# Perceiver, second cross-attention: another order for TensorE's sums, scores, spreads and value products

## The chip, the cores and the metric

The kernel runs on the eight cores of one Trainium2 chip. Each core computes one of the eight batch entries on its own; nothing is exchanged. The time is that of the slowest core on the device, in microseconds (us), and before the change its median is 285.36 us over 2 runs (284.83 to 285.88).

On each core TensorE (PE) multiplies matrices and transposes by a multiplication with the identity, into PSUM banks. VectorE (DVE) and ScalarE (ACT) read PSUM and work elementwise, POOL works on SBUF alone, and SyncE (SP) issues the loads. Each engine works through its instructions in the order of the program and waits on semaphores.

## The reference

The model has two layers of three parts each: cross-attention, self-attention, feed-forward, each added to the 64 latent rows `x`. The change lies in the second layer's cross-attention, in which the 64 latent rows attend to 1024 context rows and to themselves, with 16 heads of 64:

```python
xn, ln = layer_norm(x, g_x, b_x), layer_norm(latents, g_l, b_l)   # x: the context, latents: the 64 rows
q = ln @ Wq
k, v = split(concatenate([xn, ln], axis=1) @ Wkv)                 # 1024 + 64 keys
sim = einsum('bhid,bhjd->bhij', split_heads(q) * 64 ** -0.5, split_heads(k))
attn = softmax(where(mask, sim, max_neg), axis=-1)
out = einsum('bhij,bhjd->bhid', attn, split_heads(v))
return layer_norm(out @ Wout, g_o, b_o)
```

Behind it stand the second self-attention and 32 experts of which eight are chosen for each row; the result is `x`, 64 x 256 for each batch entry.

## The kernel before, in words

**Tiling.** The keys lie in nine tiles of 128: one with the 64 latent rows (tile 0), eight with the context. The 16 heads are worked on in 8 pairs (`PAIRS`); a pair's 2 x 64 queries fill 128 columns. Two pairs make a chunk, and there are four chunks (`CHUNKS`). Pairs 2j and 2j + 1 belong to chunk j.

**One chunk.** TensorE multiplies keys by queries (`scores`, line 1284) in five groups: four of two key tiles each, and one with tile 0 alone. They go round four halves of psA and psB, so a group waits until VectorE has masked the one four places before (`masked`). VectorE adds the mask (line 1139) into the chunk's probability buffer `pr` (two buffers, by turns), then takes the maximum over the nine tiles for each of the two pairs (`top_of`, line 1165). TensorE turns these two maxima (`turn_top`, line 1291), VectorE reduces them to one peak a query (`peak_of`, line 1170), TensorE spreads the peaks over all partitions (`spread`, line 1297), VectorE subtracts them (`shift`, line 1176), and ScalarE takes the exponential (line 251).

**Sums.** The weighted sums are done on the normed context rows themselves and multiplied by the values' weights afterwards. To keep fp32 accuracy in fp32r products, the probabilities are split into a *lead* `ph` (ScalarE, line 258, `weigh_lead`) and a *rest* `pl` = probability - lead (line 264, `weigh_rest`; POOL for pairs 1 to 5, VectorE for pairs 0, 6 and 7), and the rows into `hi` and `lo`. `weigh_sums` makes, for each of nine tiles, the three products lead x hi, lead x lo and rest x hi (lines 74, 75, 76), 27 in all, into psE for even pairs and psF for odd ones. It waits for the rest before its first product.

**What follows a pair's sums.** VectorE inverts the sum of the weights (line 285), ScalarE normalises (line 292, into `un`), TensorE turns the two pairs of a chunk (`weigh_turn`, line 301, into psC), ScalarE copies them (line 1225, into `uT`), TensorE multiplies by the values' weights (`weigh_values`, line 311, into psC again), and ScalarE copies the result (line 320, into `headT`). Since the turn and the values use the same bank, the turn waits for the copy of the values of the chunk before.

**What sets the order.** All orders are written by hand, one list an engine. `cross1_tensor` has the order of TensorE, in a loop `for j in range(1, CHUNKS + 1)`; I call its passes rounds 1 to 4. Round j works on the scores of chunk j, the sums of pairs 2j - 3 and 2j - 2, and the turn and values of pairs 2j - 4 and 2j - 3. Rounds 1 to 3 have scores; round 4 has none. Behind the loop stand pair 7's sums and the last part (turns, values, output projection). `cross1_scalar`, `cross1_vector` and `cross1_pool` have the other engines' orders: in each round ScalarE does exponential and lead of both pairs of chunk j - 1, normalises pair 2j - 3, copies the turned pairs, normalises pair 2j - 2, and copies the values of pairs 2j - 4 and 2j - 3. These three functions are not changed.

`keep_clock` puts filler matmuls with the identity (line 114) where TensorE would stand still. The same lines 74 to 76 also make the keys of the context (`keys1_make`), whose last part stands in round 1.

Of the kernel before, what the change touches and what calls it, by code (L numbers as in the profile page):

```python
# [24 lines left out]
CORES, N, S, D = 8, 64, 1024, 256  # L25
KD = D // P
KT = S // P
K9 = KT + 1
H, DH = 16, 64
INNER = H * DH  # L30
PAIRS = INNER // P
# [33 lines left out]
def need(engine, sem, value):  # L65

    if value > 0:
        engine.wait_ge(sem, value)


def three(pe, out, left, right, start, stop):

    (lh, ll), (rh, rl) = left, right
    pe.matmul(out, lh, rh, start=start, stop=False)  # L74
    pe.matmul(out, lh, rl, start=False, stop=False)  # L75
    return pe.matmul(out, ll, rh, start=False, stop=stop)  # L76
# [191 lines left out]
def weigh_sums(pe, k, w, e, tiles=None):  # L268
    tiles = range(w.tiles) if tiles is None else tiles
    e += w.before  # L270
    if tiles.start == 0:
        pe.wait_ge(w.rested, e + 1)
        need(pe, w.normed, e - 1)
    for t in tiles:
        last = three(pe, w.banks[e % 2][:, 0:D + 2], (w.ph[e % 2][:, t, :], w.pl[e % 2][:, t, :]),
                     (k.hi[:, w.first + t, :], k.lo[:, w.first + t, :]), t == 0, t == w.tiles - 1)
    if tiles.stop == w.tiles:
        last.then_inc(w.summed, 1)


def weigh_invert(v, k, w, e):
# [23 lines left out]
def weigh_values(pe, k, w, wv, first, count, to):  # L305
    pe.wait_ge(w.copied, w.before + first + count)
    need(pe, w.valued_copied, w.before + first)
    for c in range(count):
        p = first + c
        for d in range(KD):  # L310
            last = pe.matmul(to[:, c * P:(c + 1) * P], wv[:, d, p * P:(p + 1) * P], k.uT[p % 2][:, d, :],
                             start=(d == 0), stop=(d == KD - 1))
    last.then_inc(w.valued, count)
# [767 lines left out]
CHUNKS = PAIRS // 2  # L1081
TILE_GROUPS = [(t, t + 1) for t in range(1, K9, 2)] + [(0,)]
GROUPS9 = len(TILE_GROUPS)
SCORE_BANKS = 4
LAST_SCORES_AFTER = 4
TOP_AFTER = 5


def cross1_pool(pool, k):
# [163 lines left out]
def cross1_tensor(pe, k):  # L1253
    c, q, w = k.c1, k.q1, k.c1.w
    keys1_make(pe, k, UNITS_AT_NORM)
    keep_clock(pe, k, k.psF, AT_NORM)
    norm_turn(pe, k, q.n, k.y, k.psC)
    query_project_tensor(pe, k, q, "wq1")

    pe.wait_ge(c.latents_lo, 2)  # L1260
    for half in range(2):
        part = slice(half * HALF, half * HALF + HALF)
        for d in range(KD):
            last = three(pe, k.psA[:, part], (k.hiT[:, d, 0:P], k.loT[:, d, 0:P]), (k.c0.wkh[:, d, part], k.c0.wkl[:, d, part]),
                         d == 0, d == KD - 1)
    last.then_inc(c.latents_made, 1)
    query_turn_tensor(pe, k, q)
    pe.wait_ge(c.latents_copied, 1)
    for p in range(PAIRS):
        last = pe.transpose(k.psF[:, p * N:(p + 1) * N], c.latent_rows[:, p * P:(p + 1) * P], k.ident[0:N, 0:N])  # L1270
    last.then_inc(c.latents_turned, 1)
    pe.wait_ge(q.blocks, q.nth)

    def scores(j, groups):
        for g in groups:
            n = j * GROUPS9 + g
            need(pe, c.masked, n - SCORE_BANKS + 1)
            if g == 0:
                pe.wait_ge(k.p1.taken, 4 * (j + 1) if j < 2 else KEY_UNITS)
            for u, t in enumerate(TILE_GROUPS[g]):  # L1280
                for e in range(2):
                    p = 2 * j + e
                    keys = c.latent_keys[:, p, :] if t == 0 else k.keys1[p][:, (t - 1) * P:t * P]
                    last = pe.matmul(cross1_score(k, n)[:, u, e * P:(e + 1) * P], keys, k.qd[:, p, :], start=True, stop=True)  # L1284
            last.then_inc(c.scored, 1)

    def turn_top(j):
        pe.wait_ge(c.topped, 2 * (j + 1))
        need(pe, c.shifted, 2 * j)
        for e in range(2):  # L1290
            last = pe.transpose(k.psD[:, e * P:(e + 1) * P], c.top[:, e * P:(e + 1) * P], k.ident[:, :])
        last.then_inc(c.topT, 1)

    def spread(j):
        pe.wait_ge(c.peaked, j + 1)
        for e in range(2):
            last = pe.transpose(k.psD[:, QQ + e * P:QQ + (e + 1) * P], c.peak[:, e:e + 1].to_broadcast([P, P]), k.ident[:, :])
        last.then_inc(c.spread, 1)

    k.stream.wait(pe, "wv1")  # L1300
    wv = k.stream.at("wv1", KD)
    scores(0, range(SCORE_BANKS))
    pe.wait_ge(c.latents_keyed, 1)
    scores(0, range(SCORE_BANKS, GROUPS9))
    keys1_make(pe, k, 2)
    turn_top(0)
    keep_clock(pe, k, k.psF, 3)
    spread(0)
    pe.wait_ge(k.p1.rows_lo, 1)
    for j in range(1, CHUNKS + 1):  # L1310

        first, ended = 2 * j - 2, 2 * j - 4
        if j < CHUNKS:
            scores(j, range(SCORE_BANKS))
        if j >= 2:
            weigh_sums(pe, k, w, ended + 1, range(0, LAST_SCORES_AFTER))
        if j < CHUNKS:
            scores(j, range(SCORE_BANKS, GROUPS9))
        if j >= 2:
            weigh_sums(pe, k, w, ended + 1, range(LAST_SCORES_AFTER, K9))  # L1320
        weigh_sums(pe, k, w, first, range(0, TOP_AFTER) if j > 1 else range(K9))
        if j == 1:
            keys1_make(pe, k, 1)
        if j < CHUNKS:
            turn_top(j)
        if j >= 2:
            pe.wait_ge(w.valued_copied, w.before + ended)
            weigh_turn(pe, k, w, ended, 2)
        if j > 1:
            weigh_sums(pe, k, w, first, range(TOP_AFTER, K9))  # L1330
        if j < CHUNKS:
            spread(j)
        if j >= 2:
            weigh_values(pe, k, w, wv, ended, 2, k.psC)
    weigh_sums(pe, k, w, PAIRS - 1, range(0, TOP_AFTER))
    pe.wait_ge(w.valued_copied, w.before + PAIRS - 2)
    weigh_turn(pe, k, w, PAIRS - 2, 1)
    weigh_sums(pe, k, w, PAIRS - 1, range(TOP_AFTER, K9))

    pe.wait_ge(c.shifted, 2 * CHUNKS)  # L1340
    weigh_values(pe, k, w, wv, PAIRS - 2, 1, k.psD)
    k.stream.wait(pe, "wo1")
    wo = k.stream.at("wo1", PAIRS)
    over_slices(pe, k.psA, k.headT, wo, PAIRS, range(PAIRS - 2))
    weigh_turn(pe, k, w, PAIRS - 1, 1)
    pe.wait_ge(w.valued_copied, w.before + PAIRS - 1)
    over_slices(pe, k.psA, k.headT, wo, PAIRS, range(PAIRS - 2, PAIRS - 1))
    weigh_values(pe, k, w, wv, PAIRS - 1, 1, k.psD)
    keep_clock(pe, k, k.psB, 3)
    pe.wait_ge(w.valued_copied, w.before + PAIRS)  # L1350
    over_slices(pe, k.psA, k.headT, wo, PAIRS, range(PAIRS - 1, PAIRS)).then_inc(c.done, 1)
# [575 lines left out]
```

## Time and profile before

| what | us |
|---|---|
| median of the runs before | 285.36 (284.83 to 285.88) |
| profiled execution, its own time | 285.95 |
| its span on the slowest core (core 2) | 284.1 |
| spans of all eight cores | 281.3 to 284.1 |
| TensorE busy | 255.5 (90%) |
| weight loads (PEld) busy | 202.8 (71%) |
| VectorE, ScalarE, POOL busy | 169.6 (60%), 121.4 (43%), 61.2 (22%) |
| chain that ended last, by engine | PE 61%, DVE 25%, issue 6%, ACT 4%, DMA 2% |

A span runs from a core's first to its last instruction. In a timeline, a row has the start, the duration, the engine, the line, the operation with output and inputs, and the count of merged instructions. In square brackets stands how long the engine was idle before the row, and which instruction ended that. An fp32 matmul appears as two records in the trace, so a score group of four matmuls is eight records; fp32r products and transposes are one record each. The granted clock (PEclk) is TensorE's, 1.00 being 2.4 GHz. The second cross-attention's chunks lie between 162 and 230 us of the span.

### The profile page before, as it was taken

Reading aid. Unit: us, or ns where it says so; the run is one execution under the profiler, and the core shown is the slowest. Engines: PE = TensorE matmul, PEld = TensorE weight load, DVE = VectorE, ACT = ScalarE, POOL = GpSimd, SP = SyncE. Lnnn points to the kernel's source line nnn. Section 1 sums busy time; section 2 is a strip of 40 time slices with the busy share of each in tenths; the row PEclk is TensorE's granted clock in tenths of the full one; section 3 lists DMA queues with packets and bytes.
Section 4 is the critical chain, followed back from the end, with each engine's and each line's share of the span. In section 5 each row is a group of like instructions: output and inputs, shape, how many; then the busy total and the mean of one; then the engine's idle time right before and its main releaser. Section 6 shows DMA issues by size and latency. Waiting matters only on the chain.

```text
span 284.1 us, 5548 instructions; the slowest of 8 cores (281.3 to 284.1 us)
## 1 busy us (share of the span) xinstructions
PE 255.5 (90%) x2266; PEld 202.8 (71%) x2266; DVE 169.6 (60%) x352; ACT 121.4 (43%) x206; POOL 61.2 (22%) x55
## 2 busy tenths in 40 slices
PE   7589999999989898988999888798987999998994
PEld 7476788889977546765557677697977887765551
DVE  2897899877820458552126389897874054475342
ACT  1264435555994457352313227154547332171110
POOL 1005828846151200000340000333330020000000
PEclk9889999999999999999999999999999999999998
DMA  6993798977054993047049600099970099400000
GB/s 97 312 349 101 180 275 238 311 234 225 0 196 137 287 310 153 3 148 280 17 157 288 249 0 2 14 306 316 351 277 0 13 271 317 180 0 2 2 0 10
DMA packets 9626, 46.95 MB, mean 165 GB/s; under 512 B 1536, under 2 KB 1792, under 8 KB 6656
## 3 DMA queue, kind: packets, MB, share of 16 engines
q1 hardware_dynamic: 9600, 46.59, 52.2%
q8 instruction: 18, 0.29, 0.4%
q14 instruction: 8, 0.07, 0.1%
HBM read 42.32 MB, written 0.07 MB: 149 GB/s over the span
## 4 chain that ended last, share of the span: by engine, by line
PE 61%; DVE 25%; issue 6%; ACT 4%; DMA 2%; SPq 0%; DVEq 0%; ACTq 0%
PE psA L1064 5%; PE psE L1578 3%; PE psF L74 3%; PE psF L76 3%; PE psF L75 3%; PE psA L74 2%; PE psE L92 2%; DMA raw<-in_ctx 2%; DVE workspace L1165 2%; DVE workspace L1139 2%; PE psE L83 2%; PE psA L1284 2%; PE psA L1564 2%; PE psA L75 2%; PE psA L76 2%
## 5 line engine op out<-in xcount | busy, mean ns | idle before, releaser
L264 POOL TENSOR_TENSOR pl<-workspace,ph 128x1152 fp32r<-128x1152 f32 x5 | 13.3, 2663 | 50.4 <-ACT ph L258 50.4
L74 PE MATMUL psE<-ctx_hi,ph 128*128 128x258 f32 x68 | 19.9, 293 | 2.8 <-DVE pl L264 2.8
L74 PE MATMUL psF<-ctx_hi,ph 128*128 128x258 f32 x68 | 20.2, 297 | 0.0
L76 PE MATMUL psF<-ctx_hi,pl 128*128 128x258 f32 x68 | 19.3, 283 | 0.0
L75 PE MATMUL psF<-ctx_lo,ph 128*128 128x258 f32 x68 | 19.2, 283 | 0.0
L76 PE MATMUL psE<-ctx_hi,pl 128*128 128x258 f32 x68 | 19.2, 282 | 0.0
L75 PE MATMUL psE<-ctx_lo,ph 128*128 128x258 f32 x68 | 19.2, 282 | 0.0
L74 PEld LDWEIGHTS psE<-ctx_hi,ph 128*128 128x128 f32 x68 | 12.9, 189 | 3.2 <-DVE pl L264 3.2
L251 ACT ACTIVATE turned<-turned 128x1024 f32<-128x1024 f32 x8 | 8.5, 1060 | 13.1 <-DVE turned L483 13.1
L472 DVE TENSOR_TENSOR workspace<-psA,workspace 128x1024 f32<-128x1024 f32 x10 | 11.9, 1219 | 3.0 <-PE psA L76 3.0
L1165 DVE TENSOR_REDUCE workspace<-workspace 128x128 f32<-128x1152 f32 x6 | 13.1, 2201 | 0.1
L75 PEld LDWEIGHTS psF<-ctx_lo,ph 128*128 128x128 f32 x68 | 12.9, 190 | 0.0
L75 PEld LDWEIGHTS psE<-ctx_lo,ph 128*128 128x128 f32 x68 | 12.9, 190 | 0.0
L74 PEld LDWEIGHTS psF<-ctx_hi,ph 128*128 128x128 f32 x68 | 12.9, 190 | 0.0
L76 PEld LDWEIGHTS psF<-ctx_hi,pl 128*128 128x128 f32 x68 | 12.8, 189 | 0.0
L76 PEld LDWEIGHTS psE<-ctx_hi,pl 128*128 128x128 f32 x68 | 12.8, 189 | 0.0
L114 PE MATMUL psE<-ident 128*128 128x128 f32 x64 | 11.2, 353 | 1.5 <-POOL ident L389 1.5
L114 PE MATMUL psA<-ident 128*128 128x128 f32 x100 | 12.5, 279 | 0.0
L114 PEld LDWEIGHTS psA<-ident 128*128 128x128 f32 x100 | 11.6, 192 | 1.1 <-issue 1.1
L264 DVE TENSOR_TENSOR pl<-turned,ph 128x1024 fp32r<-128x1024 f32 x8 | 9.9, 1234 | 3.8 <-ACT ph L258 3.8
L751 POOL TENSOR_TENSOR raw<-raw,ctx_rows 128x256 f32<-128x256 f32 x8 | 9.5, 1186 | 11.6 <-DVE turned L483 11.6
L258 ACT ACTIVATE ph<-workspace 128x1152 fp32r<-128x1152 f32 x8 | 9.3, 1166 | 6.2 <-PE psF L76 5.6
(455 smaller groups left out, 667.7 us busy)
## 6 DMA issues: line engine op xcount, KB each, us to landing
workspace<-workspace SPq DMA_DIRECT2D x32, 128.0 KB, 2.5
turned_e<-in_e SPq DMA_DIRECT2D x3, 768.0 KB, 8.1
probs_e<-in_e SPq DMA_DIRECT2D x3, 768.0 KB, 8.4
rows_e<-in_e SPq DMA_DIRECT2D x3, 768.0 KB, 13.6
slot_b<-in_f_w SPq DMA_DIRECT2D x2, 1024.0 KB, 6.8
probs_h<-in_f_h SPq DMA_DIRECT2D x2, 1024.0 KB, 8.7
rows_h<-in_f_h SPq DMA_DIRECT2D x2, 1024.0 KB, 14.9
weights_e<-in_e SPq DMA_DIRECT2D x2, 768.0 KB, 13.7
```

The lines of the kernel that those rows point to most:

```text
L74: pe.matmul(out, lh, rh, start=start, stop=False)
L75: pe.matmul(out, lh, rl, start=False, stop=False)
L76: return pe.matmul(out, ll, rh, start=False, stop=stop)
L114: pe.matmul(bank[:, 0:P], k.ident[:, :], k.ident[:, :], start=True, stop=True)
L251: a.activation(pr, pr, ACT.Exp).then_inc(w.exped, 1)
L258: a.activation(w.ph[e % 2][:, 0:w.tiles, :], pr, ACT.Copy).then_inc(w.led, 1)
L264: engine.tensor_tensor(w.pl[e % 2][:, 0:w.tiles, :], pr, w.ph[e % 2][:, 0:w.tiles, :].bitcast(F32), ALU.subtract).then_inc(w.rested, 1)
L472: last = v.tensor_tensor(to, k.psA[:, :], by, ALU.mult)
L751: pool.tensor_tensor(k.raw[:, u, :], k.raw[:, u, :], k.ctx_rows[:, 0, :], ALU.mult).then_inc(c.multiplied, 1)
L1064: last = pe.matmul(t.sums[g][N * h:N * h + N, :], t.hT[layer % 2][:, slice_, :], w[:, s, h * F0_GROUP:(h + 1) * F0_GROUP], start=(slice_ = ...
L1165: v.tensor_reduce(c.top[:, cols], c.pr[j % 2][:, :, cols].rearrange("p k q -> p q k"), AX.X, ALU.max).then_inc(c.topped, 1)
L1578: last = pe.matmul(k.psE[N * h:N * h + N, 0:D], t.hT[j % RING][:, N * h:N * h + N], w[:, h, :], start=(j == 0), stop=(j == COUPLES - 1))
```

## The change: another order for TensorE in this stage

Only TensorE's order is changed, in `cross1_tensor`, with one new function:

- The sums of the first pair of a round (pair 2j - 2) are made by `weigh_sums_from_lead`: first the 18 products with the lead, as soon as the lead is written, then a wait for the rest, then the nine products with the rest. All 27 now stand ahead of the turn of the maxima. Before, five tiles stood ahead of it and four behind the turn of the finished pairs.
- The first group of scores of the next chunk stands between the turn and the spread (rounds 1 and 2), so that the next round starts with its second group.
- The values of a round's finished pairs no longer end the round. They stand in the next round, behind the scores of groups 2 to 4.
- In round 4 and behind it, the values of pairs 4 and 5 stand behind the first three tiles of pair 7's sums, and the turn of pair 6 behind the next three.

```diff
@@ -276,6 +276,21 @@
                      (k.hi[:, w.first + t, :], k.lo[:, w.first + t, :]), t == 0, t == w.tiles - 1)
     if tiles.stop == w.tiles:
         last.then_inc(w.summed, 1)
+
+
+def weigh_sums_from_lead(pe, k, w, e):
+
+    e += w.before
+    out, ph, pl = w.banks[e % 2][:, 0:D + 2], w.ph[e % 2], w.pl[e % 2]
+    pe.wait_ge(w.led, e + 1)
+    need(pe, w.normed, e - 1)
+    for t in range(w.tiles):
+        pe.matmul(out, ph[:, t, :], k.hi[:, w.first + t, :], start=(t == 0), stop=False)
+        pe.matmul(out, ph[:, t, :], k.lo[:, w.first + t, :], start=False, stop=False)
+    pe.wait_ge(w.rested, e + 1)
+    for t in range(w.tiles):
+        last = pe.matmul(out, pl[:, t, :], k.hi[:, w.first + t, :], start=False, stop=(t == w.tiles - 1))
+    last.then_inc(w.summed, 1)
 
 
 def weigh_invert(v, k, w, e):
@@ -1083,7 +1098,7 @@
 GROUPS9 = len(TILE_GROUPS)
 SCORE_BANKS = 4
 LAST_SCORES_AFTER = 4
-TOP_AFTER = 5
+VALUES_AFTER, TURN_AFTER = 3, 6
 
 
 def cross1_pool(pool, k):
@@ -1311,14 +1326,16 @@
 
         first, ended = 2 * j - 2, 2 * j - 4
         if j < CHUNKS:
-            scores(j, range(SCORE_BANKS))
+            scores(j, range(min(j - 1, 1), SCORE_BANKS))
+        if j >= 3:
+            weigh_values(pe, k, w, wv, ended - 2, 2, k.psC)
         if j >= 2:
             weigh_sums(pe, k, w, ended + 1, range(0, LAST_SCORES_AFTER))
         if j < CHUNKS:
             scores(j, range(SCORE_BANKS, GROUPS9))
         if j >= 2:
             weigh_sums(pe, k, w, ended + 1, range(LAST_SCORES_AFTER, K9))
-        weigh_sums(pe, k, w, first, range(0, TOP_AFTER) if j > 1 else range(K9))
+        weigh_sums_from_lead(pe, k, w, first)
         if j == 1:
             keys1_make(pe, k, 1)
         if j < CHUNKS:
@@ -1326,16 +1343,16 @@
         if j >= 2:
             pe.wait_ge(w.valued_copied, w.before + ended)
             weigh_turn(pe, k, w, ended, 2)
-        if j > 1:
-            weigh_sums(pe, k, w, first, range(TOP_AFTER, K9))
+        if j < CHUNKS - 1:
+            scores(j + 1, range(1))
         if j < CHUNKS:
             spread(j)
-        if j >= 2:
-            weigh_values(pe, k, w, wv, ended, 2, k.psC)
-    weigh_sums(pe, k, w, PAIRS - 1, range(0, TOP_AFTER))
+    weigh_sums(pe, k, w, PAIRS - 1, range(0, VALUES_AFTER))
+    weigh_values(pe, k, w, wv, PAIRS - 4, 2, k.psC)
+    weigh_sums(pe, k, w, PAIRS - 1, range(VALUES_AFTER, TURN_AFTER))
     pe.wait_ge(w.valued_copied, w.before + PAIRS - 2)
     weigh_turn(pe, k, w, PAIRS - 2, 1)
-    weigh_sums(pe, k, w, PAIRS - 1, range(TOP_AFTER, K9))
+    weigh_sums(pe, k, w, PAIRS - 1, range(TURN_AFTER, K9))
 
     pe.wait_ge(c.shifted, 2 * CHUNKS)
     weigh_values(pe, k, w, wv, PAIRS - 2, 1, k.psD)
```

On TensorE, in round 2, this stood from the turn of the maxima (psD from workspace) to the next round's sums of an odd pair (psF); psC from `un` is the turn of two pairs, psC from `uT` their values, psA and psB from `qd` the scores:

```order
L1291 MATMUL psD<-ident,workspace 128x128 x2
L301 MATMUL psC<-ident,un 128x128 x4
L74 MATMUL psE<-ctx_hi,ph_53 128x258
...
L1297 MATMUL psD<-ident,c_peak 128x128 x2
L311 MATMUL psC<-uT,slot_d 128x128 x4
L1284 MATMUL psB<-qd,raw 128x128 x4
L1284 MATMUL psA<-qd,raw 128x128 x8
L1284 MATMUL psB<-qd,raw 128x128 x4
L74 MATMUL psF<-ctx_hi,ph_54 128x258
```

And this stands there now:

```order
L292 MATMUL psE<-ctx_hi,pl_55 128x258 x9
L1306 MATMUL psD<-ident,workspace 128x128 x2
L316 MATMUL psC<-ident,un 128x128 x4
L1299 MATMUL psB<-qd,raw 128x128 x4
L1312 MATMUL psD<-ident,c_peak 128x128 x2
L1299 MATMUL psA<-qd,raw 128x128 x8
L1299 MATMUL psB<-qd,raw 128x128 x4
L326 MATMUL psC<-uT,slot_d 128x128 x4
L74 MATMUL psF<-ctx_hi,ph_54 128x258
```

The pair's last products (psE) went ahead of the turn, a score group came between turn and spread in their place, and the values went behind the other three groups.

In round 3 nothing but the turn of the pairs is left between turn and spread, and the values of the pairs turned there open round 4:

```order
L292 MATMUL psE<-ctx_hi,pl_55 128x258 x9
L1306 MATMUL psD<-ident,workspace 128x128 x2
L316 MATMUL psC<-ident,un 128x128 x4
L1312 MATMUL psD<-ident,c_peak 128x128 x2
L326 MATMUL psC<-uT,slot_d 128x128 x4
L74 MATMUL psF<-ctx_hi,ph_54 128x258
```

Before, that place had the turn, the pairs' turn, twelve products of the sums, the spread and the values.

## Rows read from the trace of the kernel before

**Rows 1.** Cores view: span and mean granted TensorE clock of three cores.

```profile
core 0: 283.8 us, clock 0.993
...
core 2: 284.1 us, clock 0.990
...
core 4: 281.8 us, clock 1.000
```

**Rows 2.** Timeline of TensorE, core 2, rounds 1 to 3 (columns as above).

```profile
176.82 0.39 PE L74 MATMUL psE<-ctx_hi,ph 128*128 128x258 f32 x1 [1.26 <-DVE pl L264]
...
180.18 0.39 PE L74 MATMUL psF<-ctxT_hi,wk_hi 128*128 128x512 f32 x1
...
182.70 0.44 PE L1291 MATMUL psD<-ident,workspace 128*128 128x128 f32 x2 [1.00 <-DVE workspace L1165]
...
183.65 0.43 PE L1297 MATMUL psD<-ident,c_peak 128*128 128x128 f32 x2 [0.52 <-DVE c_peak L1170]
...
191.21 0.28 PE L74 MATMUL psE<-ctx_hi,ph 128*128 128x258 f32 x1
...
194.53 0.44 PE L1291 MATMUL psD<-ident,workspace 128*128 128x128 f32 x2 [1.38 <-DVE workspace L1165]
...
195.16 0.36 PE L74 MATMUL psE<-ctx_hi,ph 128*128 128x258 f32 x1
...
196.68 0.38 PE L1297 MATMUL psD<-ident,c_peak 128*128 128x128 f32 x2
196.90 1.05 PE L311 MATMUL psC<-uT,slot_d 128*128 128x128 f32 x8
...
198.68 1.95 PE L1284 MATMUL psA<-qd,raw 128*128 128x128 f32 x16
```

**Rows 3.** Timeline of VectorE, core 2: the fifth group of scores masked.

```profile
189.60 0.42 DVE L1139 TENSOR_TENSOR workspace<-psB,c_maskb 128x256 f32<-128x256 f32 x1 [0.47 <-PE psB L1284]
...
203.45 0.42 DVE L1139 TENSOR_TENSOR workspace<-psB,c_maskb 128x256 f32<-128x256 f32 x1 [1.19 <-PE psB L1284]
```

**Rows 4.** Timeline of TensorE, core 2, rounds 3 and 4 and the last part.

```profile
208.36 0.44 PE L1291 MATMUL psD<-ident,workspace 128*128 128x128 f32 x2 [1.33 <-DVE workspace L1165]
...
210.51 0.38 PE L1297 MATMUL psD<-ident,c_peak 128*128 128x128 f32 x2
...
216.54 0.39 PE L74 MATMUL psE<-ctx_hi,ph 128*128 128x258 f32 x1 [1.52 <-DVE pl L264]
...
224.67 0.61 PE L311 MATMUL psD<-uT,slot_d 128*128 128x128 f32 x4
```

**Rows 5.** Timeline of ScalarE, core 2: copies, exponential and lead of round 3.

```profile
195.44 0.66 ACT L1225 ACTIVATE uT<-psC 128x256 f32<-128x256 f32 x2 [2.51 <-PE psC L301]
...
198.57 1.16 ACT L251 ACTIVATE workspace<-workspace 128x1152 f32<-128x1152 f32 x1
199.82 1.16 ACT L258 ACTIVATE ph<-workspace 128x1152 fp32r<-128x1152 f32 x1
```

**Rows 6.** Timeline of POOL, core 2: the rest of pair 4.

```profile
201.06 2.66 POOL L264 TENSOR_TENSOR pl<-workspace,ph 128x1152 fp32r<-128x1152 f32 x1 [5.77 <-ACT ph L258]
```

**Rows 7.** Timelines of TensorE at the kernel's start, cores 0, 2, 7, 7, 4.

```profile
10.38 1.97 PE L601 MATMUL psB<-ident,raw 128*128 128x128 f32 x8 [2.56 <-DVE raw L434]
...
11.78 4.02 PE L114 MATMUL psE<-ident 128*128 128x128 f32 x20
...
9.14 2.40 PE L114 MATMUL psE<-ident 128*128 128x128 f32 x20
13.16 0.76 PE L601 MATMUL psF<-ident,raw 128*128 128x128 f32 x4 [1.62 <-DVE raw L434]
...
13.05 0.76 PE L601 MATMUL psF<-ident,raw 128*128 128x128 f32 x4 [1.71 <-DVE raw L434]
```

**Rows 8.** Windows of cores 0 and 7: busy by engine, clock, DMA share, GB/s.

```profile
11.00:11.50 0.50, 0.50 (x5) 0.50 (x4) 0.50 (x2) 0.00 (x0) 0.00 (x0) 0.50 0.73 262
...
15.00:15.50 0.50, 0.50 (x5) 0.50 (x4) 0.47 (x2) 0.50 (x2) 0.00 (x0) 0.50 1.17 213
```

## The prediction

> **What bounds the kernel now.** The profiled execution took 285.95 us, of which the slowest core's span is 284.1; the two timed runs give a median of 285.36, 0.59 below it. I make the sum against 285.95 and take the 0.59 off at the end. I read the cores first: cores 0 and 2 are the late ones, and core 4 stands for the rest, which are 2 us earlier [rows 1]. Only what happens on cores 0 and 2 reaches the time. Then I read TensorE in order of time through the second cross-attention. A round j handles two pairs of heads: scores, maxima, their turn (L1291), their spread (L1297), and beside these the weighted sums of the two pairs before. TensorE stands still in it before the sums of pair 0 (1.26), before the turn of round 1's maxima (1.00), before its spread (0.52), before the turns of round 2 (1.38) and round 3 (1.33), and before pair 6's sums (1.52) [rows 2, 4]. From 182.70, the turn of round 1, to 224.67, the first value product of the last part, these idles are 0.52 + 1.38 + 1.33 + 1.52 = 4.75 us of 41.97. So the stage is bound by TensorE's own work plus four waits, and the change can win at most about 4.75 there. VectorE is the other half of the loop: it masks the scores, and waits 0.47 and 1.19 us for the fifth group of scores in rounds 2 and 3 [rows 3].
>
> **The change, part by part.** The number of matmuls stays; only their order and their waits move. A pair's sums are 27 matmuls: 176.82 to 180.18 is 3.36 us, or 0.12 each [rows 2]. Values and a group of scores are eight records each, 16 from 196.90 to 198.68, so 0.89 a piece [rows 2].
>
> *Round 1, sums from the lead.* The 18 products with the lead start when the lead is written, not when the rest is, so the 1.26 us wait goes and sums and key products end about 1.3 earlier. Nothing is won here: the turn at 182.70 waits for VectorE's maxima, so the idle before it grows from 1.00 to about 2.3. The first score group of round 2 now stands between turn and spread. The spread was 0.95 after the turn; the group takes 0.89 on top of the turn's 0.27, so the spread comes at 183.86 instead of 183.65: 0.21 lost.
>
> *Round 2.* The shift and masking start 0.21 later, but the other scores are done 0.68 earlier (0.89 less 0.21), so VectorE's wait of 0.47 goes and its maxima come 0.26 earlier: turn at 194.27 (was 194.53). TensorE starts pair 2's sums at 191.21 - 0.68 = 190.53 and all 27 end at 193.8, ahead of the turn; the idle falls from 1.38 to under 0.5. Turn of the maxima and of the finished pair take 0.63 (194.53 to 195.16), the next group of scores 0.89: spread at 195.80 (was 196.68), 0.88 won [rows 2].
>
> *Round 3.* Behind the spread (0.27) follow three groups (2.68) and the values (0.89): pair 3's sums start at 199.64. Before, they stood behind the values and four groups: 196.90 + 5 x 0.89 = 201.35, so 1.7 earlier; I keep 1.6, as the last records of a run overlap the next. The fifth group and the maxima behind it follow, so the turn comes at 206.76 (was 208.36). VectorE, free at 202.26 before, is free at 201.4 and waits less, 0.4 instead of 1.19 [rows 3, 4].
>
> *What queues behind the moved values.* ScalarE works in order, and its copy of the values stands ahead of the next exponential. Before, that came 1.67 after the values' start (198.57 against 196.90) [rows 2, 5]; now the values start at 198.75, so it starts at 200.42, 1.85 later than before. The lead of pair 4 is written 2.41 after that (198.57 to 199.82 + 1.16), at 202.83. TensorE comes to pair 4 at 199.64 + 3.78 (sums of pair 3 and the fifth group) = 203.42: cover 0.6. POOL starts 0.08 later and takes 2.66 for the rest [rows 6], so it is there at 205.57, and TensorE wants it after 18 products, at 205.6: no cover left. I cost this at nothing, but whatever ScalarE or POOL is later here falls straight on the end.
>
> *Rounds 3 and 4, end.* With the sums ahead of the turn, the spread comes 0.95 after it: 207.71 (was 210.51), 2.80 won. The values of pairs 2 and 3 need ScalarE's two copies of the turned pairs, which ended 0.94 after both turns (195.44 + 0.66 against 195.16) [rows 2, 5]: 206.76 + 0.63 + 0.94 = 208.33, an idle of about 0.25. Pair 5's sums run from 209.2 (values' 0.89 behind) to 212.5. Pair 6's lead is there at 208.33 + 1.67 + 2.41 = 212.4; its rest, on VectorE behind pair 5's sums, made the 1.52 wait and so is there by 212.5 + 1.5 = 214.0, before the 18 products end at 214.7. So the wait at 216.54 goes, and these sums start at 212.5 and end at 215.8. Pair 7's lead comes one exponential and one lead (2.4) behind pair 6's, at 214.8, and its rest, by the same 1.4 of VectorE, at 216.2; from 216.24 on stand 27 products in three parts of 1.16, with the values (0.89) and a turn (0.14) between them: 216.24 + 3.48 + 0.89 + 0.14 = 220.75 against 224.67 [rows 4].
>
> Sum: **3.92 us** from the order of the work. It answers to the 4.75 us of idle less what is left: under 0.5, 0.25 and, ahead of pair 7, up to 0.4. What lies behind 224.67 waits for none of it: the loads of the experts' weights are released by the same sums and move with them. Without the next term: 285.95 - 3.92 = 282.03, as a median 281.4.
>
> **The clock.** The idle of round 1, now 2.3 us, is longer than any in this stage before. Idles of 1.33 to 1.52 us stand in the stage three times a core, 24 in all, and the granted clock stayed at 1.00. At the kernel's start core 0 idled 2.56 us and its clock went to 0.50 of full speed (1.2 of 2.4 GHz), and so did core 7's after 1.62; core 4 idled 1.71 and its clock is 1.00 over the whole span [rows 1, 7, 8]. The new idle lies between these; I put the chance of a fall at 0.5 to 0.6 a core, and at 0.75 for at least one of the two late cores. The price: 20 filler matmuls took 4.02 us on core 2 in such a stretch, 2.40 on core 7 outside one, so 1.62 lost [rows 7]. The fall would lie over the scores behind the turn. TensorE has about 0.45 of idle before round 2's turn (194.27 less 193.8), so 1.2 reaches the end. Least: 0, no fall. Most: 1.6, no slack. I take 1.2, as TensorE works without a break there and the fall on either late core counts. Forecast: 3.92 - 1.2 = 2.7, so 283.2 as this execution, **282.6 as the median**.
>
> The Trainium skill, page "TensorE: Matmul & The Clock Gate", section on why this matters for kernels, warns only of idle gaps between bursts that are longer than this one; by it the clock would hold and the first rival's 281.4 would come out. The trace disagrees with it at core 7, whose 1.62 us went before a fall.
>
> **The rivals.**
> 1. *The clock holds* on cores 0 and 2: 281.4. For it: 24 idles of up to 1.52 in this stage and core 4's 1.71. Against: cores 0 and 7 at the start. Chance 0.27.
> 2. *ScalarE and POOL hold the sums.* The exponential of pair 4 comes 1.85 later, and the rest of pair 4 has no cover. If the lead or the rest comes 1.2 us later than in my sum in round 3, and again in round 4, 2.4 of the 3.92 goes and 1.5 is left: 283.9. For it: POOL's 2.66 us exactly reaches the time of need. Against: each later wait here has cover of its own. Chance 0.13.
> 3. *Slower.* The clock falls at round 1's idle and stays at 1.2 GHz: each stretch like core 2's costs 1.62. The gain of 3.92 with the slack of 0.45 is used up from 4.37 / 1.62 = 2.7 stretches on; three cost 4.86, so 0.5 slower: 285.9. For it: the stage stays full of short waits. Against: core 2's mean clock of 0.990 leaves at most 0.01 x 284.1 / 0.5 = 5.7 us at 1.2 GHz in the whole span [rows 1], so its fall before was one short stretch, and here TensorE works on behind it. Chance 0.04.
> 4. *More than the sum.* The last part wins too, because VectorE and ScalarE meet TensorE with less waiting: 279.5. Nothing in the rows gives it. Chance 0.04.
> That the change does not do what it says is excluded by the order of its instructions. The forecast, a fall on a late core, keeps 0.50; 0.02 is left for what I do not see.
>
> **How the numbers follow.** Two runs before lie 0.5 to either side of their median, which I add to each case. The range takes in the forecast (1.2, or 0.8 to 1.6 for the fall: 282.2 to 283.0), the first rival down to 280.9 and the second up to 284.4. A difference of 2% (5.7 us) is about what a measurement of this kernel can tell from no change. Faster by more needs less than 279.65: part of case 4 and what I do not see, 0.04. Slower by more, above 291.1: 0.01. Within: 0.95.
>
> **What would show it.** In the changed trace: the idle before round 1's turn about 2.3, and at the next turns under 0.5; spreads of rounds 2 and 3 earlier by 0.9 and 2.8 against the round 1 turn (less 1.2 if the clock fell); exponential of pair 4 behind the values' copy, 4.6 us after the spread; no wait at pair 6's sums; the granted clock at 0.50 behind round 1's turn on core 0 or 2, or not. I am wrong if new idles on TensorE wait for POOL's rest or ScalarE's lead, if the turns still come after VectorE by over 1 us, or if the gain in the stage is given back behind it.

## The result and the profile after

The changed kernel takes 283.0 us (median of all its runs; 281.1 is the shortest). Against the kernel before, run on the same chip, the ratio is **0.9902, 95% interval 0.9877 to 0.9927**. On the 285.36 of before that is 282.6 (281.9 to 283.3), the number that was forecast. It is under 2%, but the interval excludes no change. A second timing on another occasion gave 0.9872 (0.984 to 0.9904). Ratios, and the means below, use only executions in which neither die was held at a lower clock over the whole span.

The profiled execution after took 281.3 us, its slowest core's span is 279.5. The cores view answers to [rows 1]:

```profile
core 0: 277.6 us, clock 1.000
core 1: 279.5 us, clock 1.000
core 2: 278.4 us, clock 1.000
core 3: 278.9 us, clock 0.990
core 4: 278.7 us, clock 0.990
core 5: 279.4 us, clock 0.994
core 6: 278.9 us, clock 0.994
core 7: 278.5 us, clock 1.000
```

Every core is earlier, and the order has changed: cores 0 and 2, the late ones before, are no longer late, and the slowest, core 1, has a full clock. The page's busy line and its chain of waits show the rest:

```profile
PE 255.0 (91%) x2266; PEld 201.7 (72%) x2266; DVE 171.8 (61%) x352; ACT 121.0 (43%) x206; POOL 60.3 (22%) x55
...
PE 53%; DVE 24%; DMA 9%; issue 7%; ACT 4%; SPq 2%; DVEq 0%; ACTq 0%
```

TensorE is busy for as long as before (255.5), in a span that is 4.6 shorter: idle time went, not work. The 9% of DMA in the chain lies in core 1's first 60 us, ahead of the stage.

The stage on core 1, TensorE's timeline (start, duration, engine, line, operation, count, and in brackets the idle before and what ended it); it answers to [rows 2, 4]:

```profile
181.99 0.44 PE L1306 MATMUL psD<-ident,workspace 128*128 128x128 f32 x2 [2.34 <-DVE workspace L1180]
182.26 1.06 PE L1299 MATMUL psB<-qd,slot_f 128*128 128x128 f32 x8
183.16 0.38 PE L1312 MATMUL psD<-ident,c_peak 128*128 128x128 f32 x2
183.38 1.06 PE L1299 MATMUL psB<-qd,slot_f 128*128 128x128 f32 x8
184.27 1.95 PE L1299 MATMUL psA<-qd,slot_f 128*128 128x128 f32 x16
...
193.52 0.44 PE L1306 MATMUL psD<-ident,workspace 128*128 128x128 f32 x2 [0.37 <-DVE workspace L1180]
...
195.12 0.38 PE L1312 MATMUL psD<-ident,c_peak 128*128 128x128 f32 x2
...
198.02 1.06 PE L326 MATMUL psC<-uT,slot_d 128*128 128x128 f32 x8
...
206.12 0.38 PE L1306 MATMUL psD<-ident,workspace 128*128 128x128 f32 x2
...
207.02 0.43 PE L1312 MATMUL psD<-ident,c_peak 128*128 128x128 f32 x2
207.69 1.16 PE L326 MATMUL psC<-uT,slot_d 128*128 128x128 f32 x8 [0.23 <-ACT uT L1240]
...
211.95 0.38 PE L288 MATMUL psE<-ctx_hi,ph 128*128 128x258 f32 x1
...
220.13 0.61 PE L326 MATMUL psD<-uT,slot_d 128*128 128x128 f32 x4
```

I read it from the turn of round 1. The first value product of the last part comes 38.14 behind it, where it came 41.97 behind it before. The four waits of before (0.52, 1.38, 1.33, 1.52) are gone but for 0.37 ahead of round 2's turn; 0.23 ahead of the values of round 4 is new. Cores 0, 2 and 7 read the same (38.11 to 38.16).

On the other four cores the stretch is 39.38 to 39.45. Core 3 shows why, in its timeline:

```profile
179.96 0.44 PE L1306 MATMUL psD<-ident,workspace 128*128 128x128 f32 x2 [2.33 <-DVE workspace L1180]
...
181.34 1.89 PE L1299 MATMUL psB<-qd,slot_f 128*128 128x128 f32 x8
183.03 2.79 PE L1299 MATMUL psA<-qd,slot_f 128*128 128x128 f32 x16
...
192.76 0.44 PE L1306 MATMUL psD<-ident,workspace 128*128 128x128 f32 x2
```

and in its windows (stretch, its length and TensorE's busy time with count, granted clock, DMA share, GB/s):

```profile
180.00:181.00 1.00, 1.00 (x9) 1.00 1.00 418
181.00:182.00 1.00, 1.00 (x9) 0.68 1.07 424
182.00:183.00 1.00, 1.00 (x6) 0.50 1.00 418
183.00:184.00 1.00, 1.00 (x7) 0.50 1.07 406
184.00:185.00 1.00, 1.00 (x8) 0.61 0.98 362
```

The granted clock goes to 0.50 (1.2 of 2.4 GHz) some 1.4 us behind round 1's turn and is back by 185. The scores there last 1.89 and 2.79 instead of core 1's 1.06 and 1.95. The next turn finds no idle: the fall has eaten the 0.37 of slack and pushed the rest, 1.3 us, to the end.

### The profile page after: what moved, and what is told of

It reads as the page before. It is cut to its first block, busy times and chain, and to the rows that moved or that the text cites. A ratio compares the mean times of both kernels' runs of the same rounds, so it can differ in the third digit from the quotient of the medians.

```text
span 279.5 us, 5548 instructions; the slowest of 8 cores (277.6 to 279.5 us)
## 1 busy us (share of the span) xinstructions
PE 255.0 (91%) x2266; PEld 201.7 (72%) x2266; DVE 171.8 (61%) x352; ACT 121.0 (43%) x206; POOL 60.3 (22%) x55
## 4 chain that ended last, share of the span: by engine, by line
PE 53%; DVE 24%; DMA 9%; issue 7%; ACT 4%; SPq 2%; DVEq 0%; ACTq 0%
DMA workspace<-workspace 6%; PE psA L1079 5%; PE psE L1595 3%; DVE workspace L1154 3%; DMA tables<-in_tables 3%; PE psE L92 2%; PE psE L83 2%; PE psF L74 2%; PE psA L1581 2%; PE psF L76 2%; PE psF L75 2%; DVE workspace L487 2%; PE psF L114 2%; PE psB L74 2%; DVE workspace L1180 2%
## 5 line engine op out<-in xcount | busy, mean ns | idle before, releaser
L264 DVE TENSOR_TENSOR pl<-turned,ph 128x1024 fp32r<-128x1024 f32 x8 | 12.1, 1510 | 4.4 <-ACT ph L258 4.4
L1191 DVE TENSOR_TENSOR workspace<-workspace,psD 128x1152 f32<-128x1152 f32 x8 | 10.5, 1350 | 2.6 <-PE psD L1312 2.6
L114 PE MATMUL psE<-ident 128*128 128x128 f32 x64 | 10.0, 326 | 1.5 <-POOL ident L404 1.5
L74 PE MATMUL psA<-ctxT_hi,wk_hi 128*128 128x512 f32 x24 | 10.1, 422 | 1.0 <-DVE wk_lo L396 0.8
L74 PE MATMUL psB<-ctxT_hi,wk_hi 128*128 128x512 f32 x26 | 11.0, 422 | 0.1
L114 PEld LDWEIGHTS psE<-ident 128*128 128x128 f32 x64 | 9.6, 240 | 1.5 <-POOL ident L404 1.5
L74 PE MATMUL psE<-ctx_hi,ph 128*128 128x258 f32 x32 | 9.3, 291 | 1.5 <-DVE pl L264 1.5
L251 ACT ACTIVATE workspace<-workspace 128x1152 f32<-128x1152 f32 x8 | 9.3, 1158 | 3.2 <-DVE workspace L1191 3.1
L498 DVE TENSOR_SCALAR turned<-psB 128x1024 f32<-128x1024 f32 x8 | 9.8, 1223 | 1.1 <-PE psB L107 0.8
```

What stands on the lines that cost most here:

```text
L114: pe.matmul(bank[:, 0:P], k.ident[:, :], k.ident[:, :], start=True, stop=True)
L251: a.activation(pr, pr, ACT.Exp).then_inc(w.exped, 1)
L264: engine.tensor_tensor(w.pl[e % 2][:, 0:w.tiles, :], pr, w.ph[e % 2][:, 0:w.tiles, :].bitcast(F32), ALU.subtract).then_inc(w.rested, 1)
L498: v.tensor_scalar(c.pr.rearrange("p t (h n) -> p h t n", h=2), k.psB[:, :].rearrange("p (h t n) -> p h t n", h=2, t=KT), CLIP, -CLIP, ALU. ...
L1191: v.tensor_tensor(part, part, peakb[:, None, e, :].to_broadcast([P, K9, P]), ALU.subtract).then_inc(c.shifted, 1)
```

## The experiments

Each is the changed kernel with one edit, or the kernel before with one part of the change. "Stretch" is round 1's turn to the first value product of the last part, as above; "fell" are the cores of the profiled execution whose clock fell in that stretch. My theory: the order wins 3.9 on every core, from the lead-first sums above all, and the 2.3 us idle ahead of round 1's turn makes the clock fall. Rivals: the moved values or the early score group carry the gain; the falls come from the denser work, not from the idle; the falls cost the kernel's time nothing.

| kernel | ratio to before on the same chip (95%) | stretch without a fall, us | fell |
|---|---|---|---|
| changed | 0.9902 (0.9877 to 0.9927) | 38.11 to 38.16 | 4 of 8 |
| changed, again | 0.9872 (0.984 to 0.9904) | 38.10 to 38.14 | 4 of 8 |
| fillers ahead of round 1's turn | 0.9883 (0.9824 to 0.9941) | 38.09 to 38.14 | 0 of 8 |
| round 1 waits for the rest | 0.9879 (0.9807 to 0.9951) | 38.11 to 38.13 | 0 of 8 |
| values back at the round's end | 0.9923 (0.9893 to 0.9954) | 39.03 to 39.09 | 3 of 8 |
| no early score group | 0.9957 (0.9916 to 0.9997) | 38.77 to 38.85 | 5 of 8 |
| rounds 2 to 4 wait for the rest | 1.011 (1.006 to 1.016) | 41.87 | 5 of 6 |
| early group ahead of the turn | 0.9878 (0.9845 to 0.9911) | 37.64 to 37.71 | 2 of 8 |
| before, round 1 from the lead alone | 1.0049 (1.0029 to 1.0069) | 41.97 | 7 of 8 |
| early group ahead, round 1 waits | 0.986 (0.983 to 0.9889), again 0.9878 (0.983 to 0.9927) | 37.58 to 37.64 | 0 of 8 |

**Fillers ahead of round 1's turn.** The idle is filled with 16 records of TensorE work and nothing else changes:

```diff
         if j == 1:
             keys1_make(pe, k, 1)
+            keep_clock(pe, k, k.psC, 8)
```

> The changed kernel with eight filler matmuls into psC between round 1's key products and the turn of its maxima, where TensorE now idles 2.34 us. Clock theory (the order wins 3.9 us between round 1's turn and the last part, and a fall of the clock behind that idle takes 1.2 of it back on about half of the cores, and so on nearly every execution's slowest core): no core at a granted clock of 0.50 behind the turn, the stretch from the turn to the last part about 38.1 us on all eight cores, the ratio to before 0.986 to 0.988 where the change has 0.990. Rival (the slowest core is set elsewhere, and the falls do not reach the time): no falls either, but the ratio stays at 0.990.

The timeline of core 1:

```profile
180.47 1.95 PE L114 MATMUL psC<-ident 128*128 128x128 f32 x16
183.00 0.44 PE L1306 MATMUL psD<-ident,workspace 128*128 128x128 f32 x2 [0.58 <-DVE workspace L1180]
```

The idle is 0.57 to 0.61 and no core falls in the stage; all eight have the 38.1 that only four had. So the idle makes the falls. The kernel's time, though, is not clearly better than the changed kernel's: its interval holds both theories. That is taken up below.

**Round 1 waits for the rest.** The other way to shorten that idle is to put the wait back where it was.

```diff
-        weigh_sums_from_lead(pe, k, w, first)
+        if j == 1:
+            weigh_sums(pe, k, w, first)
+        else:
+            weigh_sums_from_lead(pe, k, w, first)
```

> The changed kernel, but pair 0's sums in round 1 wait for the rest as before (the other rounds still start from the lead). Clock theory: the idle ahead of round 1's turn is 1.0 us again, no core falls, nothing is lost because VectorE's maxima set that turn; stretch 38.1 us on all cores, ratio 0.986 to 0.988, as with the fillers. Rival (the lead start in round 1 is worth something of its own): ratio 0.990 or above.

The idle ahead of the turn is 0.99 to 1.03, no core falls, and all have 38.1; the ratio is again not clearly better than the changed kernel's. On the same chip the kernel without the early score group, further below, keeps the 2.3 us of idle, and five of its cores fell.

**Before, with round 1 from the lead alone.** The same idle without the rest of the change.

```diff
-        weigh_sums(pe, k, w, first, range(0, TOP_AFTER) if j > 1 else range(K9))
+        if j > 1:
+            weigh_sums(pe, k, w, first, range(0, TOP_AFTER))
+        else:
+            weigh_sums_from_lead(pe, k, w, first)
```

> The kernel before, with one thing changed: pair 0's sums in round 1 start from the lead. Clock theory: nothing is won, the idle ahead of round 1's turn grows from 1.0 to 2.3 us, about half of the cores fall to 0.50 behind it, the stretch of 42.0 us becomes 43.2 to 43.7 on those, and the ratio 1.002 to 1.006. Rival (an idle of 2.3 us is harmless, and the falls in the changed kernel come from its denser work): no falls, stretch 42.0 us on all cores, ratio 1.000.

Timelines of core 3 and, behind the dots, core 5:

```profile
182.06 0.44 PE L1306 MATMUL psD<-ident,workspace 128*128 128x128 f32 x2 [2.35 <-DVE workspace L1180]
183.01 0.69 PE L1312 MATMUL psD<-ident,c_peak 128*128 128x128 f32 x2 [0.52 <-DVE c_peak L1185]
183.50 3.14 PE L1299 MATMUL psB<-qd,slot_f 128*128 128x128 f32 x16
...
179.90 0.44 PE L1306 MATMUL psD<-ident,workspace 128*128 128x128 f32 x2 [2.33 <-DVE workspace L1180]
...
181.13 1.95 PE L1299 MATMUL psB<-qd,slot_f 128*128 128x128 f32 x16
```

Behind the same idle the sixteen scores take 3.14 us on the one and 1.95 on the other. Half of the cores had been expected to fall, to 43.7 at most. Seven of eight fell, three of them for twice as long (44.7 to 44.9), and the kernel is slower than before. So the denser work of the change is not what makes the clock fall, and this part of the change taken alone is a loss.

**Rounds 2 to 4 wait for the rest.** The lead-first sums are taken out of the rounds in which they should win.

```diff
-        weigh_sums_from_lead(pe, k, w, first)
+        if j > 1:
+            weigh_sums(pe, k, w, first)
+        else:
+            weigh_sums_from_lead(pe, k, w, first)
```

> The changed kernel, but the sums of pairs 2, 4 and 6 wait for the rest before their first product (all 27 still ahead of the turn; round 1 still from the lead). Theory that the lead start carries the gain: round 2 costs nothing (rest 0.35 late against 0.4 of idle), round 3 waits 2.2 us for POOL's rest, round 4 waits 1.5 us for VectorE's; the stretch from round 1's turn to the last part is 41.5 to 42 us without a fall, as before, and the ratio 1.000 to 1.004 with the falls. Rival (the early score group and the moved values carry it): ratio 0.990 to 0.995.

Core 5, which did not fall (this profile is read on six of its cores):

```profile
203.80 0.39 PE L74 MATMUL psE<-ctx_hi,ph 128*128 128x258 f32 x1 [2.11 <-POOL pl L264]
...
214.67 0.39 PE L74 MATMUL psE<-ctx_hi,ph 128*128 128x258 f32 x1 [1.52 <-DVE pl L264]
```

The two waits, for POOL's rest and for VectorE's, stand where they were worked out and put the stretch at 41.87, all but 0.1 of what it was before. So the lead-first start is the part without which nothing is won. The time is worse than expected, for the new 2.1 us idle makes the clock fall as well: 43.4 with one fall, 44.6 to 44.7 with two. I had priced the wait, not the fall behind it.

**No early score group.**

```diff
-            scores(j, range(min(j - 1, 1), SCORE_BANKS))
+            scores(j, range(SCORE_BANKS))
...
-        if j < CHUNKS - 1:
-            scores(j + 1, range(1))
```

> The changed kernel without the early score group: rounds 2 and 3 have all four groups behind the spread again. Theory: round 2's turn comes as late as before (VectorE waits 0.47 for the fifth group), its spread follows 0.95 behind it with 0.3 of idle, and the sums of pair 3 start 0.6 later than in the change; stretch 38.7 us without a fall, falls on about half of the cores or more, ratio 0.991 to 0.993. Rival (the early group delays round 1's spread by 0.21 and wins nothing): ratio 0.990 or below.

Without a fall the stretch is 38.77 to 38.85, so the group is worth 0.65 to 0.7, as expected. One fall costs 1.3 to 1.6 here, and core 7's clock was low for twice as long (41.58). The ratio lies above the expected range, but its interval reaches into it.

**Values back at the round's end.**

```diff
-        if j >= 3:
-            weigh_values(pe, k, w, wv, ended - 2, 2, k.psC)
...
+        if j >= 2:
+            weigh_values(pe, k, w, wv, ended, 2, k.psC)
-    weigh_sums(pe, k, w, PAIRS - 1, range(0, VALUES_AFTER))
-    weigh_values(pe, k, w, wv, PAIRS - 4, 2, k.psC)
-    weigh_sums(pe, k, w, PAIRS - 1, range(VALUES_AFTER, TURN_AFTER))
+    weigh_sums(pe, k, w, PAIRS - 1, range(0, TURN_AFTER))
```

> The changed kernel, but the values of a round's pairs end that round again, as before (early score group and lead start kept). Theory: nothing changes up to round 4, where TensorE then waits 0.9 us for the copies of pairs 4 and 5 ahead of their values; stretch 39.0 us without a fall, about half of the cores fall, ratio 0.992 to 0.995. Rival (the moved values carry the gain, by letting the scores go first): stretch 40 us or more, ratio above 0.996. Other rival (the moved values cost, since ScalarE's exponential comes 1.85 later): stretch 38.1 us or less, ratio 0.990 or below.

Core 0:

```profile
206.66 1.16 PE L326 MATMUL psC<-uT,slot_d 128*128 128x128 f32 x8 [0.23 <-ACT uT L1240]
...
215.59 1.16 PE L326 MATMUL psC<-uT,slot_d 128*128 128x128 f32 x8 [0.75 <-ACT uT L1240]
```

The wait of 0.75 for ScalarE's copies is what the moved values save at the end (with 0.2 behind it: 39.05 against 38.13). Up to round 3's turn this kernel is no slower than the changed one: the turn comes 24.04 behind round 1's, against 24.13. So the copy that the moved values put ahead of the next exponential costs 0.1 at most, and the move pays in round 4 alone.

**Early group ahead of the turn.** In rounds 1 and 2 the group moves from behind the turn to ahead of it, into the idle.

```diff
+        if j < CHUNKS - 1:
+            scores(j + 1, range(1))
         if j < CHUNKS:
             turn_top(j)
...
-        if j < CHUNKS - 1:
-            scores(j + 1, range(1))
```

> The changed kernel, but the early score group stands ahead of the turn of the maxima, not between turn and spread (rounds 1 and 2). Clock theory: it fills the idle of round 1, which falls into two pieces of about 0.7 us, and no core falls; round 1's spread follows its turn by 0.95 instead of 1.17, round 2's by 0.95 instead of 1.6, so the stretch is 37.2 to 37.4 us on all cores, and the ratio 0.983 to 0.986. Rival (TensorE's work is the bound and the place of the group does not matter): stretch 38.1 us, ratio 0.988.

Core 6, one of the two that fell:

```profile
181.30 1.13 PE L1299 MATMUL psB<-qd,slot_f 128*128 128x128 f32 x8 [0.78 <-ACT raw L826]
182.87 0.44 PE L1306 MATMUL psD<-ident,workspace 128*128 128x128 f32 x2 [0.43 <-DVE workspace L1180]
183.82 0.53 PE L1312 MATMUL psD<-ident,c_peak 128*128 128x128 f32 x2 [0.52 <-DVE c_peak L1185]
184.14 1.92 PE L1299 MATMUL psB<-qd,slot_f 128*128 128x128 f32 x8
185.85 2.71 PE L1299 MATMUL psA<-qd,slot_f 128*128 128x128 f32 x16
```

The stretch gains 0.45, not the 0.7 to 0.9 expected. Round 1's spread follows its turn by 0.95, as expected. But I had overlooked that TensorE idles only 0.37 ahead of round 2's turn, for a group that takes 0.89: that turn now comes 11.73 behind round 1's, without idle, where it came at 11.52. And the clock still falls on two cores, though no single idle is longer than 0.78. Splitting an idle is not the same as filling it.

**Both stage edits, twice.** The group ahead of the turn, and round 1 waiting for its rest.

> The changed kernel with two edits of this study together: round 1's pair 0 waits for its rest as before (no idle over 1.3 us ahead of the turn), and the early score group stands ahead of the turn of the maxima. Theory (the stage's falls come from the idle ahead of round 1's turn): no core falls in the stage, stretch from round 1's turn to the last part 37.6 to 37.8 on all eight. Since the late core is then one that fell at the kernel's start, the time gains little over the group-ahead kernel: ratio 0.984 to 0.987. Rival (stage falls set the late core): without them the slowest core comes 1.3 earlier, ratio 0.981 to 0.983.

> The kernel with both stage edits (round 1 waits for its rest, early group ahead of the turn) once more, for a tighter ratio. Theory: 37.6 us in the stage on all eight cores, no fall there; the slowest core is one whose context rows came late at the kernel's start. Ratio 0.984 to 0.988. Rival (falls in the stage set the time of the changed kernel, so that without them it is 1.3 faster): 0.981 to 0.983.

No core falls in the stage and the stretch is 37.6 on all. Yet the kernel is not clearly better than the changed one, and both ratios lie above the 0.981 to 0.983 of the rival in which the falls set the time, though both intervals begin at 0.983. The turn of round 1 itself comes later: from the turn of the latent rows near the kernel's start (L188, at 18.7 to 22 us) to round 1's turn it takes 161.5 us here against 160.7. The sums wait 1.27 for the rest again, the keys end later by that, the group behind them waits 0.78 for ScalarE's copy of these keys (line 826), and the turn follows without idle. The 0.5 won in the stretch is more than given back ahead of it. Of what was tried nothing beats the changed kernel by more than the intervals.

**Which core is late.** The profile of the kernel that waits for the rest in round 1 shows the slowest core, core 1 (280.9), beside core 0 (277.6), and their starts in TensorE's timelines, core 0 and behind the dots core 1:

```profile
12.77 0.76 PE L616 MATMUL psF<-ident,raw 128*128 128x128 f32 x4 [1.13 <-DVE raw L449]
...
19.31 0.33 PE L188 MATMUL psD<-ident,y 64*128 64x64 f32 x2
...
14.48 1.12 PE L616 MATMUL psF<-ident,raw 128*128 128x128 f32 x4 [2.97 <-DVE raw L449]
...
22.46 0.34 PE L188 MATMUL psD<-ident,y 64*128 64x64 f32 x2
```

The second round of the context's rows reaches core 1 1.71 later, the clock falls within that idle of 2.97 (granted 0.83 from 13 to 14 us, 0.50 from 14 to 20), and at the latent rows' turn the core is 3.15 late. It ends 3.3 late: here the lateness is made at the kernel's start. In the profile with both edits the late cores 4 and 6 had first rows at 10.68 and 10.65 where core 0's came at 7.94.

I then put 8 more fillers at that second wait, with both stage edits and alone:

```diff
         if r == 1:
-            keep_clock(pe, k, k.psE, 10)
+            keep_clock(pe, k, k.psE, 18)
```

> As the kernel before it in this list, and 8 more filler products (some 16 records of 0.12 us, 1.9 us) at the kernel's start, where TensorE waits 1.1 us on an early core and 3.0 on a late one for the context's second round. Theory (the late core is one whose clock fell behind that wait): no fall at the start either on most cores, the wait down to about 1.1 on a late core; an early core's 0.8 of delay is taken up by its next wait of 0.84 us. Slowest core 1 to 1.6 earlier than without the fillers: ratio 0.979 to 0.983. Rival (the late core is late because its data come late, the fall costs nothing there): the same ratio as without the fillers, 0.984 to 0.987. Other rival (fillers delay the early cores' chain): 0.986 to 0.989.

> The changed kernel with only the fillers at the kernel's start. Theory (with the start's falls gone, the falls in the stage set the late core): half of the cores still fall in the stage at 1.3 each, the slowest has one fall and no more; ratio 0.983 to 0.987, some 0.5 us better than the changed kernel's 0.988 to 0.990. Rival (start falls cost nothing at the end): no better than the changed kernel.

Both are inconclusive: they left one and two executions to compare (282.8; 283.4 and 284.7, against a mean of 286.2 before), too few for a ratio. The profiles show that the second wait shrinks to 0.5 us or less and is followed by no fall, and that the fillers miss the cores whose first rows come late: core 2 of the second kernel idled 3.80 us ahead of those and fell. In the stage six of its eight cores fell.

## Why the prediction was right, and where it was not

**The order: the steps held.** From round 1's turn, forecast and measured on core 1: spread of round 1 1.16 and 1.17; turn of round 2 11.57 and 11.53, with 0.37 of idle ahead of it where under 0.5 was said; its spread 13.10 and 13.13; values 16.05 and 16.03; turn of round 3 24.06 and 24.13; its spread 25.01 and 25.03; idle before the values 0.25 and 0.23; pair 6's sums 29.8 and 29.96, without a wait; end 38.05 and 38.14. The order won 3.83 where 3.92 was said: 4.15 of the 4.75 of idle went, and the work in the stretch is 0.3 longer. The idle of up to 0.4 ahead of pair 7 did not come.

**What queues behind the moved values** was said to cost nothing with no cover left. ScalarE's timeline (exponential and lead of pair 4, as in [rows 5]), POOL's (the rests of pairs 4 and 5, as in [rows 6]), and TensorE's products with that rest:

```profile
199.69 1.16 ACT L251 ACTIVATE workspace<-workspace 128x1152 f32<-128x1152 f32 x1
200.95 1.17 ACT L258 ACTIVATE ph<-workspace 128x1152 fp32r<-128x1152 f32 x1
...
202.20 5.30 POOL L264 TENSOR_TENSOR pl<-workspace,ph 128x1152 fp32r<-128x1152 f32 x2 [8.34 <-ACT ph L258]
...
204.95 1.34 PE L292 MATMUL psE<-ctx_hi,pl 128*128 128x258 f32 x9
```

The exponential starts 17.70 behind the turn (said: 17.72). POOL's first rest takes half of 5.30 and is done at 204.85; TensorE comes for it at 204.95. It fits by 0.1. Had it not, the second rival (283.9) would have begun here.

**VectorE** still waits for the fifth group in round 3, 0.44 (said: 0.4; before 1.19, [rows 3]), and not at all in round 2:

```profile
200.99 0.42 DVE L1154 TENSOR_TENSOR workspace<-psB,c_maskb 128x256 f32<-128x256 f32 x1 [0.44 <-PE psB L1299]
```

**The clock** fell at the 2.3 us idle on 4 of 8 cores in each of two profiles (said: 0.5 to 0.6 a core), for one stretch, and cost some 1.3 of the stage (said: 1.2). The Trainium skill, page "TensorE: Matmul & The Clock Gate", section "Why this matters for your kernels", warns of idle gaps longer than this one; by it the first rival's 281.4 would have come. The measurement decides against it here: 2.3 us of idle were enough on half of the cores, 2.1 in one experiment on five of six, and filling the idle stopped the falls. Of the rivals, the third's lasting low clock did not come (one stretch a core).

**The step that missed** is "only what happens on cores 0 and 2 reaches the time", and with it the price of a fall on the time. Which core is late changes from execution to execution: in the 15 executions of the changed kernel behind the first ratio it was each of the eight at least once. Where the lateness of a core comes from can be read off the profiles. From the latent rows' turn to round 1's turn most cores take 160.7, behind the last part all take 59.4; cores differ by the start (18.7 to 22.5), by the stretch (38.1 or 39.4), and by a single mishap such as core 1's in the profile after, 1.7 between the two turns. There one of VectorE's rests took 3.43 us in place of 1.22 (line's view, core 1, min/median/max in ns):

```profile
L264 DVE TENSOR_TENSOR pl<-turned,ph x8: 1208/1220/3426, 36.1 to 81.1; 128x1024 fp32r<-128x1024 f32 x8
```

and TensorE waited 1.5 for it. In that profile cores 0 and 2 did not fall, so it is the first rival's case; its 281.3 lies near the 282.0 (281.4 as a median) given there, though by another late core.

What a fall is worth on the time stays open, as the runs give two readings. By means over executions it is little. I take the time less the mean span of the cores whose mean clock is 0.997 or more. This is 3.74 to 4.15 before (four timings), 4.47 and 4.24 for the changed kernel, and without falls in the stage 4.06 (fillers), 3.93 (round 1 waiting for the rest), 3.77 and 4.44 (both stage edits). So the falls would add some 0.3 to 0.4, but kernels of one kind scatter by as much. By the profiles it is more. The changed kernel's slowest core had not fallen in the first (core 1) and had fallen in the second (core 0, 280.7, stretch 39.41), and in the other five profiles with falls at round 1's turn in which all cores can be compared, the slowest was a core that had fallen. With the cost of its fall taken off every core, the slowest would be 0 and 1.3 earlier in the changed kernel's two and 0.7 to 1.8 in the others, an estimate from single executions. The direct ratios tell neither from nothing.

By the second timing (0.9872, or 281.7) the forecast of 282.6 was 0.9 too high; by the first it met the number. Their intervals overlap, and which is nearer is not settled. That it met the number was in part luck: the 1.2 was taken off for a fall on cores 0 or 2, as the late ones, and the late core can be any of the eight.

## What to carry to other kernels

Sum the idles of the engine that bounds a stage, and let what is left of them cap the next expectation: 4.75 was there and 4.15 of it went, and an edit that then put a group of 0.89 ahead of a turn with 0.37 of idle won 0.45, not 0.7 to 0.9. Start an accumulation with the operand that is ready first, but where the engine must wait later anyway, that only gathers the idle into one piece, and one of 2.3 us cost clock and won nothing. Filling it ended the falls, though no gain in the kernel's time stood out of the intervals. And price a mishap that strikes single cores against the slowest of all of them, not against the core that happened to be last in one profile.

## What the runs showed of the chip that was not expected

- Idle ahead of round 1's turn and falls in the stage behind it: 2.29 to 2.35 us, 32 of 54 cores over seven profiles; 0.99 to 1.03, 0 of 8; 0.57 to 0.61, 0 of 8. Idles of 0.78, 0.43 and 0.52 with short work between them: 2 of 8. Before the change 1.33 to 1.52, three times a core on eight cores: none. Why the same idle makes one core fall and not its neighbour stays open.
- A fall took 1.71 us of TensorE's time on core 3 (what its four rows of 0.68, 0.50, 0.50 and 0.61 lack of full clock), 1.3 of the stage. Four cores were low for twice as long and lost 2.7 to 2.9: three in the kernel before with round 1 from the lead, one without the early score group. On these four the clock fell ahead of the turn, still within the idle, and 0.52 of idle followed ahead of the spread. In the second profile of the changed kernel, where a score group stands in that place, core 0 fell 0.2 ahead of the turn and was low for no longer than the rest. That the second idle makes the difference was not tested.
- The 32 falls begin between 0.34 us ahead of round 1's turn, where TensorE stands still, and 1.43 behind it, over work that is already dense (core 3: 1.00 up to 181, 0.68 in the next microsecond). So the rows that look slow need not stand beside the idle.
